# Identity matmuls into the projection bank during the first attention

## The chip, the cores and the metric

One Trainium2 chip, one program on all 8 of its cores. The metric is the device time in microseconds of the slowest core. Every core runs the same instructions on different data; where one kernel is timed several times, the median is given.

## The reference, cut to what matters

Two transformer-like layers, each with a mixer and a feed-forward part, and a layer norm after each of the four. The input is 2 sequences of 512 tokens by 256. The change touches only the first mixer, a causal attention with 16 heads of width 16:

```python
qkv = jnp.einsum('bsh,oh->bso', hidden_states, w_qkv)        # 16 heads of 16
scores = jnp.einsum('bhqd,bhkd->bhqk', q, k) * scale
scores = jnp.where(causal, scores, jnp.finfo(scores.dtype).min)
probs = jax.nn.softmax(scores, axis=-1)
attn = jnp.einsum('bhqk,bhkd->bhqd', probs, v)
return jnp.einsum('bsh,oh->bso', attn, w_o)
...
x = _layernorm(x + _L0_attn_ref(x, L0_attn_w_qkv, L0_attn_w_o), axis=-1)
```

After it come a second attention with rotary embedding and 16 heads of 128, a mixture of experts, a state-space scan and a second mixture of experts. None of them changes.

## The kernel before, in words

The first attention (the code calls it stage A) works on 512 tokens in 4 tiles of 128. The 16 heads form 4 groups of 4. A step is one head of one token tile, so there are 64 steps; they are taken two at a time, as 32 pairs `u`, 8 to a group (`g = u // 8`, `at = u % 8`). Within a group the token tiles go from 0 to 3, so a pair is 128 columns wide at `at` 0 and 1 and 512 wide at `at` 6 and 7.

Each engine has its own instruction queue in program order, and semaphores tie the queues together. For pair `u`:

- TensorE runs `scores(u)`: keys by queries in two parts (L353) and the causal mask by an identity matmul (L356).
- VectorE takes the row maximum of both heads, `a_nmax` (L540).
- ScalarE takes the exponential and its sum, `a_pr` (L480).
- TensorE transposes it two pairs later, `turn(u - 2)` (L365); VectorE copies the first head's half out of PSUM (L547) and ScalarE the second's (L471).
- TensorE multiplies by the values every second pair, `weigh` (L380), into bank `ob`.

TensorE's order in a pair is `scores(u)`, `turn(u - 2)`, then `weigh`, then at most one of `inverse_sums`, `queries(g + 1)` and `keys(g + 1)`, which make the 1/sum factors at `at` 2 and the next group's queries (L312, `at` 3) and keys (L320, `at` 5). The last three share one PSUM bank, `xb`, bank 7, called the projection bank here. Its users take turns, and the semaphore `a_xb_out` counts the contents taken out of it: queries and sums by ScalarE, keys by VectorE (L504, L506). `queries_turn`, `keys_turn` and `sums_turn` give the count at which the bank is free for that user. `sc` are banks 0 to 3, where scores lie.

`scores(u)` waits for the exponentials of pair `u - 2` (`a_exp`), `turn(u)` for the exponentials of pair `u` and for both copies of pair `u - 1` (`a_prT_dve`, `a_prT_act`). After pair 31 two more pair numbers finish the transposes and weighings, then `out_project_ready` (L390) and L423 multiply by the output weights, and VectorE adds the residual into `pre` (L564), which ends the part that the change can touch.

`keep_busy(pe, dst, n)` is a helper that exists in the kernel before: it issues `n` matmuls of the bf16 identity, by itself four times over, 512 columns each, into a bank that nobody reads (its line is L168). Other stages use it 126 times in all; stage A uses it only after its last projection.

Of the kernel before, what the change touches and what calls it, by code (L numbers as in the profile page):

```python
# [64 lines left out]
def build_program(nc, a, out):  # L65
    top = ExitStack()
    with top:
# [5 lines left out]
        def sem(name):  # L73
            if name not in sems:
                sems[name] = top.enter_context(nc.semaphore(name))
            return sems[name]
# [88 lines left out]
        def keep_busy(pe, dst, n):  # L165

            for _ in range(n):
                pe.matmul(dst[:, :], ident_bf[:, :], ident_bf[:, :].unsqueeze(1).to_broadcast([P, NT, P]),  # L168
                          start=True, stop=True)
# [61 lines left out]
        with lay:  # L231
# [18 lines left out]
            sc, tp, ob, xb = bank[0:4], bank[4:6], bank[6], bank[7]  # L250
            PAIRS_A = A_STEPS // 2
            A_GPAIRS = A_GSTEPS // 2

            def rows(h):
                return slice(A_ROWS * h, A_ROWS * (h + 1))

            def pair(u):

                return u // A_GPAIRS, u // 2 % NT, (2 * (u % 2), 2 * (u % 2) + 1)

            def width(u):
                return (pair(u)[1] + 1) * P

            def sc_of(u, n):
                return sc[2 * (u % 2) + n]

            def queries_turn(g):

                return (0, 4)[g] if g < 2 else 3 * g + 1
# [7 lines left out]
            def sums_turn(g):  # L277
                return 3 * g + 6 if g < A_GROUPS - 1 else 3 * g + 4

            with nc.Block() as blk:  # L280
# [23 lines left out]
                def _(pe):  # L304
                    def queries(g):
                        if g == 0:
                            pe.wait_ge(sem("a_w0"), 16)
                            pe.wait_ge(sem("a_x"), 48)
                        else:
                            pe.wait_ge(sem("a_xb_out"), queries_turn(g))  # L310
                        for kt in range(KD):
                            ins = pe.matmul(xb, wqkv[:, g, 0, kt, :], xT[:, kt, :], start=(kt == 0), stop=(kt == KD - 1))  # L312
                        ins.then_inc(sem("a_xb_in"), 1)

                    def keys(g):
                        dst = xb if g else tp[0]
                        if g:
                            pe.wait_ge(sem("a_xb_out"), keys_turn(g))
                        for kt in range(KD):
                            ins = pe.matmul(dst, wqkv[:, g, 1, kt, :], xT[:, kt, :], start=(kt == 0), stop=(kt == KD - 1))  # L320
                        ins.then_inc(sem("a_xb_in"), 1)
# [12 lines left out]
                    def inverse_sums(g):  # L334
                        pe.wait_ge(sem("a_rwide"), g + 1)
                        pe.wait_ge(sem("a_xb_out"), sums_turn(g))
                        for i in range(NT):
                            ins = pe.transpose(xb[:, i * P:(i + 1) * P],
                                               rwide[:, i * A_G:(i + 1) * A_G, :].rearrange("p h d -> p (h d)"), ident[:, :])
                        ins.then_inc(sem("a_xb_in"), 1)  # L340

                    def scores(u):
                        g, i, heads = pair(u)
                        if u % A_GPAIRS == 0:
                            pe.wait_ge(sem("a_q"), g + 1)
                            pe.wait_ge(sem("a_k_lo"), g + 1)
                        if u >= 2:

                            pe.wait_ge(sem("a_exp"), 2 * (u - 1))
                        w = width(u)  # L350
                        for k, first in ((k_h, True), (k_l, False)):
                            for n, h in enumerate(heads):
                                pe.matmul(sc_of(u, n)[:, 0:w], qT[g % 2][rows(h), i * P:w], k[g % 2][rows(h), 0:w],  # L353
                                          start=first, stop=False)
                        for n in range(2):
                            ins = pe.matmul(sc_of(u, n)[:, i * P:w], ident_bf[:, :], mask_bf[:, :], start=False, stop=True)  # L356
                        ins.then_inc(sem("a_scores"), 1)

                    def turn(u):
                        pe.wait_ge(sem("a_exp"), 2 * u + 2)  # L360
                        for n, taken in enumerate(("a_prT_dve", "a_prT_act")):
                            if u >= 1:
                                pe.wait_ge(sem(taken), u)
                            for j in range(pair(u)[1] + 1):
                                ins = pe.transpose(tp[n][:, j * P:(j + 1) * P],  # L365
                                                   pr[(2 * u + n) % 6][:, j * P:(j + 1) * P], ident[:, :])
                            ins.then_inc(sem("a_turned"), 1)

                    def weigh(e):

                        g, i = e // NT, e % NT
                        pe.wait_ge(sem("a_prT_dve"), 2 * e + 2)
                        pe.wait_ge(sem("a_prT_act"), 2 * e + 2)
                        if e == 0:
                            pe.wait_ge(sem("a_xb_out"), values_turn(1) + 1)
                        if i == 0 and g:
                            pe.wait_ge(sem("a_out"), g)
                        for j in range(i + 1):
                            for h in range(A_G):
                                ins = pe.matmul(ob[rows(h), i * P:(i + 1) * P], val[:, j, A_G * g + h, :],  # L380
                                                prT[(A_G * e + h) % (2 * A_G)][:, j * P:(j + 1) * P],
                                                start=(j == 0), stop=(j == i))
                        ins.then_inc(sem("a_weighed"), 1)

                    def out_project_ready(t):

                        pe.wait_ge(sem("a_exp"), A_STEPS)
                        pe.wait_ge(sem("a_out"), A_GROUPS - 1)
                        for g in range(A_GROUPS - 1):
                            pe.matmul(bank[t][:, 0:D], attT[:, g, t * P:(t + 1) * P], wo[:, g, :],  # L390
                                      start=(g == 0), stop=False)
# [7 lines left out]
                    for u in range(PAIRS_A + 3):  # L399
                        g, at = u // A_GPAIRS, u % A_GPAIRS  # L400
                        if u < PAIRS_A:
                            scores(u)
                        if 2 <= u < PAIRS_A + 2:
                            turn(u - 2)
                        if u == PAIRS_A + 2:
                            pe.wait_ge(sem("a_late"), 144)
                            out_project_ready(0)
                        if u >= 4 and u % 2 == 0:
                            weigh((u - 4) // 2)
                        if at == 2 and 0 < g < A_GROUPS:  # L410
                            inverse_sums(g - 1)
                        if at == 3 and g < A_GROUPS - 1:
                            queries(g + 1)
                        if at == 5 and g < A_GROUPS - 1:
                            keys(g + 1)
# [182 lines left out]
        with lay:  # L598
# [12 lines left out]
            sc, tp, ob, xb = bank[0:2], bank[2:4], bank[4], bank[5:8]  # L611
# [1332 lines left out]
```

## Time and profile before

| | us |
|---|---|
| kernel before, median of 3 runs | 466.94 |
| lowest and highest of them | 465.46, 466.96 |
| the profiled execution's own time | 465.96 |
| its span, slowest core (core 7) | 464.2 |
| its span, fastest core (core 0) | 458.2 |
| granted TensorE clock, mean over the span, core 7 | 0.988 |
| the same on core 0 | 0.999 |

The time is the span of the slowest core and 1.8 us around it. The profile's page is of core 7; rows of other cores are named as such. In a timeline row the columns are start, duration, engine, line, operation, tiles, count and, in brackets, the idle time of that engine before the row and what ended it; the durations of matmuls in a row include the tail of the last one, so what TensorE needs for a piece is better read from one start to the next. In the table by stretches each engine's busy time is followed by its instruction count, and PEclk is the granted clock as a share of 2.4 GHz: 1.00 is 2.4 GHz and 0.50 is 1.2 GHz.

### The profile page before, as it was taken

The numbers are of one execution on the slowest core, as the hardware profiler recorded it, in microseconds if no ns is written. First come the engines' busy times: TensorE is split into PE (matmuls) and PEld (weight loads), VectorE is DVE, ScalarE is ACT, GpSimd is POOL, SyncE is SP. The second block draws the span as 40 slices with busy tenths as digits, with TensorE's granted clock in tenths as the row PEclk, the third lists the DMA queues.
The fourth block names the chain that finished last, engine by engine and source line by source line (L and its number), as shares of the span: only waits on it lengthen the run. The fifth ranks groups of instructions, "written<-read, shape, count | busy, mean of one in ns | idle before, by whom it ended". The sixth has DMA issues, their size and how long they took to land. (4 is left out here: it accounts for less than half of the span.)

```text
span 464.2 us, 7773 instructions; the slowest of 8 cores (458.2 to 464.2 us)
## 1 busy us (share of the span) xinstructions
PE 426.8 (92%) x2584; PEld 307.8 (66%) x2584; DVE 290.8 (63%) x765; ACT 297.7 (64%) x697; POOL 200.3 (43%) x189
## 2 busy tenths in 40 slices
PE   3989898889789999999999899999989898899996
PEld 1556556565667878788878788769765465655454
DVE  0475666646884867757767220557757889998422
ACT  1577576821587898988997662067436999994121
POOL 2000000040897877787786310113410799995000
PEclk9999898999999999999999999999999999999999
DMA  7900000002244211102100000050010297000000
GB/s 189 266 3 1 2 1 1 1 1 74 64 119 132 68 55 38 47 24 91 47 0 4 0 1 0 1 196 2 1 48 0 92 297 248 0 2 0 0 3 11
DMA packets 15916, 24.76 MB, mean 53 GB/s; under 512 B 4431, under 2 KB 8419, under 8 KB 15620
## 3 DMA queue, kind: packets, MB, share of 16 engines
q1 hardware_dynamic: 15876, 24.26, 17.3%
q8 instruction: 21, 0.34, 0.3%
q14 instruction: 19, 0.16, 0.1%
HBM read 24.11 MB, written 0.14 MB: 52 GB/s over the span
## 5 line engine op out<-in xcount | busy, mean ns | idle before, releaser
L908 DVE CUSTOM_DVE_ANT_0 psum<-psum,b_future 128x128 f32<-128x128 f32 (+1 forms) x64 | 32.0, 499 | 50.3 <-PE psum L696 49.0
L887 DVE SCALAR_TENSOR_TENSOR b_part<-psum,b_bqk,b_rope 64x512 f32<-64x512 f32 x64 | 48.0, 750 | 2.3
L947 POOL TENSOR_TENSOR b_qk_l<-b_qk,b_qk_h 128x512 fp32r<-128x512 f32 x32 | 40.7, 1287 | 19.6 <-ACT b_qk_h L818 19.1
L939 POOL TENSOR_TENSOR b_qk<-b_part 128x512 f32<-128x512 f32 x32 | 41.0, 1294 | 16.2 <-DVE b_part L887 16.1
L1529 ACT ACTIVATE c_decays<-c_reach,c_nega 128x512 f32<-128x512 f32 x64 | 43.7, 715 | 1.7 <-DVE c_hs L1651 0.2
L833 ACT ACTIVATE b_pr<-psum,b_nmax 128x128 f32<-128x128 f32 (+1 forms) x64 | 34.0, 531 | 16.8 <-DVE b_nmax L908 16.8
L1408 PEld LDWEIGHTS psum<-ident,c_scaled 128*128 128x128 f32 x256 | 27.4, 141 | 21.1 <-POOL c_scaled L1700 14.0
L540 DVE TENSOR_REDUCE a_nmax<-psum 128x2 f32<-128x256 f32 (+3 forms) x32 | 26.3, 821 | 21.2 <-PE psum L356 20.8
L1408 PE MATMUL psum<-ident,c_scaled 128*128 128x128 f32 x256 | 35.0, 279 | 4.9 <-POOL c_scaled L1700 2.5
L480 ACT ACTIVATE a_pr<-psum,a_nmax 128x128 f32<-128x128 f32 (+3 forms) x64 | 33.2, 525 | 5.9 <-DVE a_nmax L540 5.4
L838 ACT ACTIVATE b_pr<-b_pr,b_rsum 128x128 f32<-128x128 f32 (+1 forms) x64 | 36.0, 562 | 0.0
L585 POOL TENSOR_TENSOR b_wqk_l<-b_wqk,b_wqk_h 128x512 fp32r<-128x512 f32 x2 | 2.5, 1268 | 74.4 <-ACT b_wqk_h L491 74.4
L1642 DVE SCALAR_TENSOR_TENSOR c_decays<-c_decays,psum 128x384 f32<-128x384 f32 x64 | 33.3, 522 | 1.4 <-PE psum L1408 1.4
L168 PE MATMUL psum<-ident_bf 128*128 128x512 bf16 x126 | 30.3, 379 | 2.0 <-DVE pre L564 1.7
L734 PE MATMUL psum<-b_wo,b_attT 128*128 128x256 f32 x128 | 29.6, 380 | 1.2 <-ACT b_attT L811 1.2
L365 PE MATMUL psum<-ident,a_pr 128*128 128x128 f32 x160 | 26.3, 299 | 4.6 <-DVE a_prT L547 4.5
L1700 POOL TENSOR_SCALAR c_scaled<-c_duT,c_bT 128x512 f32<-128x512 f32 x45 | 30.4, 693 | 0.0
L1651 DVE TENSOR_TENSOR_SCAN c_hs<-c_decays,c_h,psum 128x128 f32<-128x128 f32 x64 | 29.9, 468 | 0.0
L694 PE MATMUL psum<-b_qk_h 128*128 128x128 f32 (+1 forms) x64 | 24.9, 390 | 3.6 <-POOL b_qk_l L947 3.6
L704 PE MATMUL psum<-ident,b_pr 128*128 128x128 f32 x160 | 27.9, 272 | 0.0
L662 PE MATMUL psum<-xh,b_wqk_h 128*128 128x512 f32 x64 | 25.8, 404 | 1.4 <-POOL b_wqk_l L953 1.0
L734 PEld LDWEIGHTS psum<-b_wo,b_attT 128*128 128x128 f32 x128 | 23.7, 190 | 4.3 <-issue 1.4
(256 smaller groups left out, 1134.2 us busy)
## 6 DMA issues: line engine op xcount, KB each, us to landing
b_wqk<-in_b_wqk SPq DMA_DIRECT2D x16, 256.0 KB, 3.0
d_up<-in_d_wup SPq DMA_DIRECT2D x8, 512.0 KB, 12.7
b_wv<-in_b_wv SPq DMA_DIRECT2D x8, 256.0 KB, 2.7
b_wo<-in_b_wo SPq DMA_DIRECT2D x1, 2048.0 KB, 10.6
d_dn<-in_d_wdn SPq DMA_DIRECT2D x8, 256.0 KB, 12.9
a_wqkv<-in_a_wqkv SPq DMA_DIRECT2D x4, 384.0 KB, 5.8
b_rope<-in_b_rope SPq DMA_DIRECT2D x1, 1024.0 KB, 9.0
m_up<-in_m_wup SPq DMA_DIRECT2D x4, 256.0 KB, 2.9
```

The costliest lines, as they stand in the source:

```text
L480: act.activation(pr[s % 6][:, 0:w], sc_of(u, n)[:, 0:w], ACT.Exp, bias=nmax[:, s:s + 1], scale=1.0, accum_out=ssum[:, s:s + 1]).then_inc(s ...
L734: ins = pe.matmul(op[t][:, 0:D], attT[:, h, t * P:(t + 1) * P], wo[:, h, :], start=(h == 0), stop=(h == B_H - 1))
L833: act.activation(pr[s % (LAG + 1)][:, 0:w], sc[s % 2][:, 0:w], ACT.Exp, bias=nmax[:, s:s + 1], scale=-1.0, accum_out=ssum[:, s:s + 1]).the ...
L838: act.activation(p, p, ACT.Copy, scale=rsum[:, s - 1:s]).then_inc(sem("b_pr"), 1)
L887: ins = v.scalar_tensor_tensor(out=t[lo:lo + half_p, 1, :], in0=xb_of(h, c)[hi:hi + half_p, :], scalar=bqk[lo:lo + half_p, c, 1, h:h + 1], ...
L908: v.tensor_tensor_reduce(out=x, in0=x, in1=future[:, S - w:S], scale=1.0, scalar=-LEAST, op0=ALU.add, op1=ALU.min, accum_out=nmax[:, s:s + ...
L939: pool.tensor_tensor(qk[c][:, :], part[c][:, 0, :], part[c][:, 1, :], ALU.add).then_inc(sem("b_qk"), 1)
L947: pool.tensor_tensor(qk_l[h % 2][c][:, :], qk[c][:, :], qk_h[h % 2][c][:, :].bitcast(F32), ALU.subtract).then_inc(sem("b_qk_lo"), 1)
L1408: ins = pe.transpose(driven(q)[:, j * P:(j + 1) * P], scaled[n % 2][:, j, m * P:(m + 1) * P], ident[:, :])
L1529: act.activation(decayed(q)[:, :], reach[:, m, :], ACT.Exp, scale=nega[:, m, n:n + 1]).then_inc(sem("c_da"), 1)
L1642: v.scalar_tensor_tensor(out=e, in0=e, scalar=1.0, in1=driven(q)[:, 0:PAST], op0=ALU.mult, op1=ALU.mult, accum_out=h0[:, q:q + 1]).then_in ...
L1700: pool.tensor_scalar(scaled[n % 2][:, j, :], duT[:, j, :], bT[:, j, n:n + 1], 0.0, ALU.mult, ALU.add).then_inc(sem("c_scaled_pool"), 1)
```

## The change

Between `scores(u)` and `turn(u - 2)`, TensorE now issues identity matmuls at some pairs. Four go into `sc[3]` at pair 0 and two into the projection bank at each of the pairs 1 and 2. Three go into the projection bank at `at` 6 and 7 of every group (pairs 6, 7, 14, 15, 22, 23, 30, 31), three at `at` 0 (pairs 8, 16, 24, 32) and three at each of the pair numbers 33 and 34. That makes 4 + 4 + 24 + 12 + 6 = 50. Ahead of each batch into the projection bank stands a wait on `a_xb_out`, so that its previous content has been taken. At `at` 6 and 7 that previous content is the next group's keys, in the last group the sums of the group before.

```diff
                         if u < PAIRS_A:
                             scores(u)
+                        if u == 0:
+                            keep_busy(pe, sc[3], 4)
+                        elif u <= 2:
+                            pe.wait_ge(sem("a_xb_out"), queries_turn(1))
+                            keep_busy(pe, xb, 2)
+                        elif at >= A_GPAIRS - 2:
+                            pe.wait_ge(sem("a_xb_out"), sums_turn(g))
+                            keep_busy(pe, xb, 3)
+                        elif at == 0 or u > PAIRS_A:
+                            pe.wait_ge(sem("a_xb_out"), sums_turn(g - 1))
+                            keep_busy(pe, xb, 3)
                         if 2 <= u < PAIRS_A + 2:
                             turn(u - 2)
```

On TensorE, at the first three pairs of the stage (L353 and L356 are the scores, L168 the identity matmuls, L365 the transposes):

```order
+L168 MATMUL psum<-ident_bf 128x512 x4
 L353 MATMUL psum<-a_k_h,a_qT 128x128 x2
 L353 MATMUL psum<-a_k_l,a_qT 128x128 x2
 L356 MATMUL psum<-mask_bf,ident_bf 128x128 x2
+L168 MATMUL psum<-ident_bf 128x512 [waits a_xb_out]
+L168 MATMUL psum<-ident_bf 128x512
 L353 MATMUL psum<-a_k_h,a_qT 128x256 [waits a_exp]
```

Nothing is moved; the second pair's scores now stand behind four identity matmuls and the third pair's behind two more.

On TensorE, at pair 6, where the first group's last token tile begins and the keys of the second group have just been issued:

```order
 L353 MATMUL psum<-a_k_l,a_qT 128x512 x2
 L356 MATMUL psum<-mask_bf,ident_bf 128x128 x2
+L168 MATMUL psum<-ident_bf 128x512 [waits a_xb_out]
+L168 MATMUL psum<-ident_bf 128x512 x2
 L365 MATMUL psum<-ident,a_pr 128x128 [waits a_prT_dve,a_exp]
 L365 MATMUL psum<-ident,a_pr 128x128 x2
```

The transposes of pair 4 now stand behind the wait and behind three identity matmuls. Pairs 7 and 8 get the same insertion, and so do the later groups.

## Rows read from the trace of the kernel before

**Rows 1.** Spans and mean granted clock by core, three of the eight.

```profile
core 0: 458.2 us, clock 0.999
core 2: 463.7 us, clock 0.989
core 7: 464.2 us, clock 0.988
```

**Rows 2.** Stretches of core 7, then of core 2 (columns as explained above).

```profile
33.20:36.40 3.20, 2.88 (x28) 2.52 (x32) 1.20 (x3) 2.10 (x8) 0.00 (x0) 0.50 0.01 3
...
74.20:77.40 3.20, 3.20 (x32) 2.51 (x32) 0.86 (x2) 2.10 (x9) 0.00 (x0) 0.50 0.00 0
...
122.30:125.50 3.20, 3.20 (x9) 2.62 (x9) 0.61 (x4) 2.41 (x7) 3.20 (x3) 0.50 0.30 82
```

**Rows 3.** Timeline of VectorE, first maximum and first residual sum: core 0.

```profile
16.42 0.43 DVE L540 TENSOR_REDUCE a_nmax<-psum 128x2 f32<-128x256 f32 x1 [1.61 <-PE psum L356]
...
94.37 0.42 DVE L564 TENSOR_TENSOR pre<-psum,res 128x256 f32<-128x256 f32 x1 [0.89 <-PE psum L423]
```

**Rows 4.** The same two of core 7.

```profile
18.02 0.42 DVE L540 TENSOR_REDUCE a_nmax<-psum 128x2 f32<-128x256 f32 x1 [1.61 <-PE psum L356]
...
100.38 0.42 DVE L564 TENSOR_TENSOR pre<-psum,res 128x256 f32<-128x256 f32 x1 [0.89 <-PE psum L423]
```

**Rows 5.** The same two of core 2.

```profile
17.99 0.42 DVE L540 TENSOR_REDUCE a_nmax<-psum 128x2 f32<-128x256 f32 x1 [1.61 <-PE psum L356]
...
98.61 0.42 DVE L564 TENSOR_TENSOR pre<-psum,res 128x256 f32<-128x256 f32 x1 [0.89 <-PE psum L423]
```

**Rows 6.** Timeline of TensorE, core 7: a batch of 15 identity matmuls after stage A.

```profile
107.74 3.40 PE L168 MATMUL psum<-ident_bf 128*128 128x512 bf16 x15
```

**Rows 7.** Timeline of core 0, stage's start: ScalarE takes values; TensorE.

```profile
15.84 0.66 ACT L447 ACTIVATE a_val<-psum 128x256 f32<-128x256 f32 x2 [1.07 <-PE psum L330]
...
16.32 0.33 PE L353 MATMUL psum<-a_k_h,a_qT 32*128 32x128 f32 x2
...
17.74 0.39 PE L353 MATMUL psum<-a_k_h,a_qT 32*128 32x256 f32 x2 [0.77 <-ACT a_pr L480]
...
19.54 0.41 PE L365 MATMUL psum<-ident,a_pr 128*128 128x128 f32 x2 [0.20 <-DVE a_prT L547]
```

**Rows 8.** Timeline of core 0, all engines, pairs 6 to 9 (first group change).

```profile
26.18 0.50 PE L353 MATMUL psum<-a_k_h,a_qT 32*128 32x512 f32 x2
...
26.96 0.82 PE L365 MATMUL psum<-ident,a_pr 128*128 128x128 f32 x6
27.01 0.69 DVE L506 TENSOR_TENSOR a_k_l<-psum,a_k_h 128x512 fp32r<-128x512 f32 x1
...
28.29 0.49 PE L353 MATMUL psum<-a_k_h,a_qT 32*128 32x512 f32 x2
...
29.68 0.84 PE L365 MATMUL psum<-ident,a_pr 128*128 128x128 f32 x6 [0.44 <-DVE a_prT L547]
...
30.69 0.33 PE L353 MATMUL psum<-a_k_h,a_qT 32*128 32x128 f32 x2 [0.17 <-ACT a_pr L480]
...
31.94 1.06 PE L365 MATMUL psum<-ident,a_pr 128*128 128x128 f32 x8 [0.59 <-DVE a_prT L547]
...
33.73 0.33 PE L353 MATMUL psum<-a_k_h,a_qT 32*128 32x128 f32 x2
...
34.42 0.42 DVE L540 TENSOR_REDUCE a_nmax<-psum 128x2 f32<-128x256 f32 x1 [1.12 <-PE psum L356]
```

**Rows 9.** Timeline of core 0, TensorE, end of the stage: transposes and output projection.

```profile
82.90 0.82 PE L365 MATMUL psum<-ident,a_pr 128*128 128x128 f32 x6
...
84.93 1.07 PE L365 MATMUL psum<-ident,a_pr 128*128 128x128 f32 x8 [1.21 <-DVE a_prT L547]
...
86.72 1.09 PE L365 MATMUL psum<-ident,a_pr 128*128 128x128 f32 x8
...
87.65 1.46 PE L390 MATMUL psum<-a_wo,a_attT 128*128 128x256 f32 x6
```

## The prediction

> **What bounds the kernel now.** The metric is the slowest core, so I read the spans of the cores first [rows 1]. The cores do the same work, yet core 0 spans 458.2 us and core 7 spans 464.2 us, and the mean granted clock goes with it: 0.999 against 0.988. The table by stretches then shows where. Core 7 has a granted clock of 0.50, the 1.2 GHz level, in three stretches of stage A, at 33.2 to 36.4, at 53.7 to 56.9 and at 74.2 to 77.4 (the first and the last stand in [rows 2]); core 0 has none. Each of the three lies where the first pairs of a new head group are scored. Before the first of them TensorE had been idle in short pieces, the longest like the 0.44 and 0.59 us in the same place on core 0 [rows 8]; it was waiting for VectorE's copies.
>
> What one costs comes from two landmarks, the first row maximum and the first residual sum. On core 0 they lie 94.37 - 16.42 = 77.95 us apart [rows 3], on core 7 100.38 - 18.02 = 82.36 us [rows 4]. Three slow stretches thus cost 4.41 us, or **1.47 us each**. Core 2 needs 98.61 - 17.99 = 80.62 us [rows 5], 2.67 more than core 0. It also has a slow stretch behind stage A, at 122.3 [rows 2]: from the residual sum to the end of its span it needs 463.7 - 98.61 = 365.1 us where core 0 needs 458.2 - 94.37 = 363.8 us. So that late one costs **1.3 us**. The change cannot remove it.
>
> At full clock, then, stage A is bound by a chain that passes between the engines. TensorE's queue is in order, and at pair 9 VectorE waits 1.12 us for it [rows 8].
>
> **The change part by part.** It adds 50 identity matmuls, in 17 batches, and 16 waits to TensorE's queue. It adds no DMA and nothing to the other queues, and removes nothing; what it may take away is the slow clock.
>
> *The price of one.* A batch of 15 lasts 3.40 us [rows 6]. The last one's tail in it is some 0.40 us by my estimate; (3.40 - 0.40) / 14 = 0.214 us from one to the next, and 3.40 / 15 = 0.227 if the tail is left in. I take 0.214. Three cost 0.64 us, two 0.43, four 0.86, all 50 10.7 us of TensorE's queue.
>
> The Trainium skill (TensorE: Matmul & The Clock Gate, Back-to-back issue gap) gives about 131 ns per matmul of 512 columns for a sustained stream of weight loads and matmuls. By it the 50 would be 50 x (0.214 - 0.131) = 4.2 us cheaper; the batch of fifteen, which is such a stream in this kernel, does not bear that out.
>
> *The start, pairs 0 to 2.* The wait of pair 1 is for the values, taken by 15.84 + 0.66 = 16.50 us on core 0 [rows 7], while TensorE gets there at about 17.8: it costs nothing. Scores of pair 1 started at 16.32 and now start at 17.18. They take 0.59, the next batch 0.43, so the scores of pair 2 start at 18.20 in place of 17.74: 0.77 us of idle time there took in the rest. With two more identity matmuls the transposes of pair 0 slip by 0.9 and the scores of pair 3 end at about 20.0, where the transposes of pair 1 started at 19.54 after an idle 0.20 [rows 7]. **Cost 0.5 us.**
>
> *A group change, pairs 6 to 9.* Pair 6's scores are issued from 26.18 and the queue is free at 26.96 [rows 8]. Now TensorE must see the next keys taken. VectorE ends L506 at 27.01 + 0.69 = 27.70, counts up after its own wait, and with the 0.14 to 0.20 us that a handover takes here TensorE resumes at 27.90: **0.94 us of new waiting**, in front of transposes that were ready. Three matmuls, 28.54. Then the old pieces by their old distances: transposes of pair 4 0.76, `weigh` 0.57, so the scores of pair 7 start at 29.87 against 28.29, 1.6 late. Their own 0.78 and 0.64 of identity put the transposes of pair 5 at 31.3 (29.68 before, where 0.44 idle time gave something back). 0.77 more and the scores of pair 8 start at 32.1 against 30.69; 0.59 and 0.64 more, and the transposes of pair 6 start at 33.3 against 31.94, the 0.59 of idle time there being used up. The scores of pair 9 follow 1.79 later, as before, at 35.1 against 33.73: **1.4 us late**.
>
> Behind the waiting TensorE are queued the transposes of pair 4, so VectorE's and ScalarE's copies of them, and ScalarE's exponentials of pair 6 behind its copy. I followed them too: they slip by 0.9 to 1.4 us and none comes later than TensorE. At pair 9 VectorE waited for TensorE already, so nothing takes the 1.4 us back. Three group changes: **4.1 us** at 1.37 each. The bounds are 0, if VectorE's own work between pairs 6 and 9 hid it all, and 0.94 + 9 x 0.214 = 2.9 each, if nothing were hidden. I take the value of the chain, since it is built from starts in one trace.
>
> *The end, pairs 30 to 34.* There are no keys to wait for. Fifteen identity matmuls, 3.2 us. The first six make the transposes of pair 29 start 1.3 late, from 82.90 to 84.2. Before those of pair 30 there were 1.21 us of idle time [rows 9], but part of it goes with the copies that slip too, and they start at 85.7 against 84.93. Then follow 0.64 before the transposes of pair 31 (86.72 to 88.1) and 0.64 before the output projection, from 87.65 to 89.7. From there TensorE is dense to the end of the stage. **Cost 2.0 us**, bounds 1.3 (the last two batches alone) and 3.2.
>
> *The slow clock.* The inserted matmuls lie in or beside the pairs where it fell, in nine batches and twenty-seven matmuls over three group changes. I take it that the three stretches of core 7 and both of core 2 go. That gives back 4.4 and 2.7 us.
>
> *Sum.* The additions come to 0.5 + 4.1 + 2.0 = **6.6 us on every core**, whether it had a slow stretch or not. Core 7: 464.2 - 4.4 + 6.6 = 466.4. Core 2: 463.7 - 2.7 + 6.6 = 467.6, with its late slow stretch kept. Core 0: 458.2 + 6.6 = 464.8. The three latest to start lie within 0.3 us of each other once stage A is even, so whichever of them also has a late slow stretch sets the time. With 1.8 us around the span that is 469.4. The runs before had a median 1.0 above the profiled execution, partly by slow stretches that would now be gone; I add 0.1 for it. **Forecast 469.5 us**, 0.55% over 466.94.
>
> **The rivals.**
>
> *No late slow stretch on a late core.* Stage A ends about 6.6 us later in each core's own time, and whether the clock falls behind it depends on where the idle time before 122 us comes to lie. Two of eight cores had one before. If none of the latest cores has it, core 7 sets the time: 466.4 + 1.8 = 468.2, or 469 with a later start like that of the median run. This counts as no change.
>
> *Faster: VectorE sets the pace of the group change.* Between pairs 6 and 8 VectorE takes the keys, two maxima of 1024 columns, a copy and the joined queries with hardly a pause. If its chain decided where pair 9 starts, TensorE's additions would be hidden, and only the start and some of the end would remain, 0.5 + 1.3. Core 7: 464.2 - 4.4 + 1.8 = 461.6, time 463.4. It is decided at pair 9: were VectorE's wait for TensorE there gone, this would hold, but it is 1.12 us before the change [rows 8]. Its chance, 0.08, also holds any other way in which the matmuls cost far less than the 0.214 us of [rows 6]. The rule of the Trainium skill above (TensorE: Matmul & The Clock Gate, Back-to-back issue gap) would be such a way: 2.4 us in place of 6.6 at the least, and the time 464.0 without a late slow stretch.
>
> *The slow clock stays.* The new wait for the keys is itself 0.94 us of idle time at each group change, more than any pause there before, and it lies ahead of the batch. If a core still falls once or twice there, it pays 1.47 each time on top: 469.5 + 1.5 = 471.0, at most 472.4. The change would then not do what its name says. Against it stand 0.64 us of dense matmuls at each of three pairs in a row.
>
> **How the numbers follow.** Forecast 0.44, no late slow stretch 0.35, faster 0.08, slow clock stays 0.13. The measurement can tell about 0.5% from no change, 2.3 us: slower is above 469.3, faster below 464.6. The forecast's own spread of about 1 us puts a little over four fifths of it above 469.3, the third case is all slower, and the second is nearly all no change. That makes slower 0.51, same 0.41, faster 0.08. The range leaves out the faster case and the worst of the slow clock: 466.9 to 471.3, from the group change at 1.0 us instead of 1.4 without a late stretch (468.2 - 1.2 = 467.0) to one slow stretch kept.
>
> **What would show it.** In the changed profile: granted clock 1.00 on every core from 20 to 95 us; first maximum to first residual sum 84.5 us on every core (77.95 + 6.6); in the timeline of a group change, TensorE idle close to 0.9 us in front of the first identity matmul of pair 6 and none before pairs 7 and 8; 0.64 us from a batch's start to the next instruction; from one group's first maximum to the next's 1.4 us more than before. The forecast is wrong if that last distance has not grown, if the slow clock is still there, or if batches go faster than 0.214 us a matmul.

## The result, and the profile after

| | kernel before | changed kernel |
|---|---|---|
| median, us | 466.51 (6 runs) | 469.26 (6 runs) |
| ratio to before, with its 95% interval | | 1.0054, 1.0041 to 1.0067 |
| profiled execution's own time | 465.96 | 469.28 |
| span of the slowest core | 464.2 (core 7) | 467.5 (core 5) |
| span of the fastest core | 458.2 (core 0) | 466.0 (core 3) |

The change makes the kernel 0.5% slower. One of its six runs, at 517.57 us, had the four cores of one die at a mean granted clock of 0.85 to 0.90, and the ratio leaves that run out. The spans of the cores and their mean granted clocks, which answer to [rows 1], tell a part of the story at once:

```profile
core 0: 466.6 us, clock 0.996
...
core 3: 466.0 us, clock 0.996
...
core 5: 467.5 us, clock 0.996
...
core 7: 466.5 us, clock 0.995
```

Before, the cores lay between 458.2 and 464.2 us and their clocks between 0.988 and 0.999. Now all eight lie within 1.5 us of each other. The even spread is what the change brought, but they have met above the slowest core of before. The table by stretches of core 0, then one late stretch of core 5 (columns as in [rows 2]):

```profile
20.00:95.00 75.00, 72.62 (x705) 45.36 (x703) 48.95 (x82) 51.27 (x163) 1.04 (x1) 1.00 0.05 15
120.00:134.00 14.00, 10.14 (x43) 7.91 (x41) 10.76 (x25) 8.72 (x23) 11.47 (x10) 0.88 0.06 22
```

```profile
126.20:129.40 3.20, 3.20 (x10) 2.70 (x9) 0.51 (x3) 2.39 (x7) 3.20 (x3) 0.50 0.24 82
```

From 20 to 95 us the granted clock is 1.00 on every core, so the slow stretches of stage A are gone. From 120 to 134 us it is 0.88 on every core: all eight now have a late slow stretch, where two of eight had one before. The landmarks of VectorE on core 0, which answer to [rows 3], with the maxima of pairs 9 and 17 between them, each the second pair of its group, and that of pair 17 in the kernel before on core 0:

```profile
17.54 0.43 DVE L551 TENSOR_REDUCE a_nmax<-psum 128x2 f32<-128x256 f32 x1 [1.61 <-PE psum L356]
...
37.17 0.42 DVE L551 TENSOR_REDUCE a_nmax<-psum 128x2 f32<-128x256 f32 x1 [1.12 <-PE psum L356]
...
57.20 0.42 DVE L551 TENSOR_REDUCE a_nmax<-psum 128x2 f32<-128x256 f32 x1 [1.12 <-PE psum L356]
...
101.32 0.42 DVE L575 TENSOR_TENSOR pre<-psum,res 128x256 f32<-128x256 f32 x1 [0.89 <-PE psum L434]
```

```profile
53.29 0.43 DVE L540 TENSOR_REDUCE a_nmax<-psum 128x2 f32<-128x256 f32 x1 [1.12 <-PE psum L356]
```

First maximum to first residual sum is 101.32 - 17.54 = **83.78 us** against 77.95 before at full clock: the additions cost stage A 5.83 us, on every core the same within 0.02. From pair 9 to pair 17 it is 57.20 - 37.17 = 20.03 us against 53.29 - 34.42 = 18.87, so **the change adds 1.16 us to a group change**. VectorE waits for TensorE 1.12 us at pair 9 as it did before, so nothing took the delay back.

TensorE at the first group change on core 0, which answers to [rows 8]:

```profile
28.45 0.28 PE L356 MATMUL psum<-mask_bf,ident_bf 128*128 128x128 bf16 x2
...
29.42 0.82 PE L168 MATMUL psum<-ident_bf 128*128 128x512 bf16 x3 [0.69 <-DVEq L520]
...
30.08 0.82 PE L365 MATMUL psum<-ident,a_pr 128*128 128x128 f32 x6
...
31.40 0.49 PE L353 MATMUL psum<-a_k_h,a_qT 32*128 32x512 f32 x2
...
32.19 0.81 PE L168 MATMUL psum<-ident_bf 128*128 128x512 bf16 x3
...
34.07 0.81 PE L168 MATMUL psum<-ident_bf 128*128 128x512 bf16 x3
...
34.72 1.04 PE L365 MATMUL psum<-ident,a_pr 128*128 128x128 f32 x8
```

The first batch waits 0.69 us for VectorE to take the keys; L520 is where VectorE counts up `a_xb_out`. A batch of three takes 30.08 - 29.42 = 0.66 and 34.72 - 34.07 = 0.65 us. The idle times of 0.44 and 0.59 us of before, which stood ahead of the transposes, are gone: identity matmuls fill them and run on past their end.

The difference of the two profiled executions, by slowest core: the first maximum 0.60 us later (18.62 on core 5 against 18.02 on core 7), which lies ahead of everything that the change adds; stage A 83.79 against 82.36, 1.43; from there to the end 365.08 against 363.80, 1.28. The sum is 3.31, and 467.49 - 464.18 = 3.31.

### The profile page after: what moved, and what is told of

It is laid out like the page before. It is cut to its first block and busy times, and to the rows that moved or that the text cites. A ratio compares the mean times of both kernels' runs of the same rounds, so it can differ in the third digit from the quotient of the medians.

```text
span 467.5 us, 7873 instructions; the slowest of 8 cores (466.0 to 467.5 us)
## 1 busy us (share of the span) xinstructions
PE 433.3 (93%) x2634; PEld 310.6 (66%) x2634; DVE 291.4 (62%) x765; ACT 296.7 (63%) x697; POOL 200.2 (43%) x189
## 5 line engine op out<-in xcount | busy, mean ns | idle before, releaser
L168 PE MATMUL psum<-ident_bf 128*128 128x512 bf16 x176 | 43.9, 379 | 4.1 <-DVEq L520 2.1
L491 ACT ACTIVATE a_pr<-psum,a_nmax 128x128 f32<-128x128 f32 (+3 forms) x64 | 33.1, 525 | 2.8 <-DVE a_nmax L551 2.5
L168 PEld LDWEIGHTS psum<-ident_bf 128*128 128x128 bf16 x176 | 16.0, 98 | 20.5 <-issue 2.9
L482 ACT ACTIVATE a_prT<-psum 128x128 f32<-128x128 f32 (+3 forms) x32 | 14.0, 439 | 20.7 <-PE psum L365 20.6
```

The costliest lines, as they stand in the source:

```text
L491: act.activation(pr[s % 6][:, 0:w], sc_of(u, n)[:, 0:w], ACT.Exp, bias=nmax[:, s:s + 1], scale=1.0, accum_out=ssum[:, s:s + 1]).then_inc(s ...
```

## The experiments

Ten kernels ran. Six of them (late_hold, before_late_hold, lean, lean_start, lean_one and wait_start_late) carry 8 identity matmuls at the late place, in the second attention. That edit was the same each time:

```diff
                     FIRST = NT * (B_H - 2)
+                    keep_busy(pe, bank[4], 8)
                     for s in range(B_STEPS):
```

**late_hold: the change, and the late place filled.** It is the changed kernel with the edit above.

> The changed kernel plus 8 identity matmuls (into bank 4, nobody reads them) ahead of the first scores of the second attention, where TensorE is idle for 2.13 us in the changed kernel. Theory: stage A costs 5.83 us more and the clock that falls behind it at about 124 us on every core costs another 1.4 us; 8 x 0.214 = 1.7 us of matmuls fit into the idle time and hold the clock, so the distance from the first residual sum to the end goes from 365.2 back to 363.8 us and the time from 469.3 to 467.9. Rival: the late slow stretch is set off by something else than that idle time and stays, time 469.3.

Measured: 467.61 us, ratio 1.0034 (1.0021 to 1.0047). Its cores need 363.80 to 363.98 us from the first residual sum to the end, and none has a late slow stretch. TensorE at that place in the changed kernel, core 0, and then in late_hold, core 4:

```profile
123.50 0.33 PE L705 MATMUL psum<-b_qk_h 128*128 128x128 f32 x1 [2.13 <-POOL b_qk_l L958]
...
124.80 0.76 PE L673 MATMUL psum<-xh,b_wqk_h 128*128 128x512 f32 x1 [0.35 <-POOL b_wqk_l L964]
```

```profile
121.57 1.90 PE L168 MATMUL psum<-ident_bf 128*128 128x512 bf16 x8
123.88 0.33 PE L705 MATMUL psum<-b_qk_h 128*128 128x128 f32 x1 [0.41 <-POOL b_qk_l L959]
...
125.17 0.47 PE L673 MATMUL psum<-xh,b_wqk_h 128*128 128x512 f32 x1 [0.34 <-POOL b_wqk_l L965]
```

TensorE waits 2.13 us for GpSimd there and the same projection matmul then lasts 0.76 us where it lasts 0.47 with the gap filled. So with the idle time filled the clock holds. From the residual sum to the end that is worth 1.0 to 1.5 us by core, and in the time 1.65 us by the medians, 0.9 by the ratios. The fill is free, because 0.41 us of idle time is still left. The idle time alone does not make the clock fall, though. It is there on all eight cores of the kernel before, of which six kept 2.4 GHz; core 0 was one of them:

```profile
116.55 0.33 PE L694 MATMUL psum<-b_qk_h 128*128 128x128 f32 x1 [2.14 <-POOL b_qk_l L947]
...
117.84 0.47 PE L662 MATMUL psum<-xh,b_wqk_h 128*128 128x512 f32 x1 [0.34 <-POOL b_wqk_l L953]
```

**before_late_hold: the late place alone.**

> The kernel before plus the same 8 identity matmuls ahead of the first scores of the second attention, and nothing in stage A. Theory: cores with three slow stretches in stage A had no late one, so the slowest core is hardly touched, time 465.5 to 466.5 (ratio 0.998 to 1.000). Rival: late slow stretches made the runs around 467 of the kernel before, then the spread narrows to 465.5 and the ratio is 0.997 or less.

Measured: 466.27 us, ratio 0.9995 (0.9978 to 1.0012). The theory holds. Four of its cores had three slow stretches in stage A, at spans of 463.2 to 464.2 us. In the kernel before, the two cores with three of them, 1 and 7, had no late one and spanned 464.1 and 464.2 us. So there stage A sets the time, and filling the late place alone changes nothing.

**lean: 15 identity matmuls in place of 50.** It is the kernel before with five identity matmuls at each group change, behind waits that have long been met there, and with the late place filled.

```diff
+                        if 7 <= u < PAIRS_A - 1 and (at == A_GPAIRS - 1 or at == 0):
+                            pe.wait_ge(sem("a_xb_out"), sums_turn(g if at else g - 1))
+                            keep_busy(pe, xb, 2 if at else 3)
```

> Identity matmuls in stage A only where TensorE was idle after the keys had been taken: 2 at the last pair of each group and 3 at the first pair of the next (15 in all in place of 50, none at the start, none at the end of the stage), with the 8 of the late place. Theory: idle time of 0.44 and 0.59 us hides nearly all, at most 0.2 us each group, and the clock holds: every core 78.0 to 78.6 us from first maximum to first residual sum, no slow stretch, slowest span about 460.5, time 462.3, ratio 0.991. Rival: 5 per group change don't hold the clock, one or more cores keep slow stretches of 1.47 us each, and the start shows them too (core 2 had one before at 19.8): time 464 to 466.

Measured: 462.69 us, ratio 0.9924 (0.9901 to 0.9948). On the six cores without a slow stretch the stage takes 77.95 to 77.98 us, that of the kernel before at full clock: the 15 matmuls are free. No core has a slow stretch at a group change. That is no luck of one execution: in all 39 executions of the kernel before that ran beside the experiments at least one core had a mean granted clock of 0.989 or less, as three slow stretches make it, while in the four of lean no core was below 0.996. Two of the eight cores in its profile have a slow stretch at the start, as the stretch of core 1 shows:

```profile
19.80:23.00 3.20, 3.20 (x13) 1.85 (x12) 1.78 (x4) 2.49 (x10) 0.00 (x0) 0.50 0.86 300
```

They are the slowest two, 460.7 and 460.5 us. The theory was right on the group changes and left out the start, which the rival had.

**no_keys_wait: all 50, without the wait for the keys.** The batch at `at` 6 goes into a score bank, so it waits for the exponentials of the pair before it, which free that bank.

```diff
-                        elif at >= A_GPAIRS - 2:
+                        elif at == A_GPAIRS - 2:
+                            pe.wait_ge(sem("a_exp"), 2 * u)
+                            keep_busy(pe, sc_of(u + 1, 0), 3)
+                        elif at > A_GPAIRS - 2:
```

> The changed kernel, but the batch at the last-but-one pair of a group goes into the next pair's score bank, which is free by then, in place of the projection bank; so TensorE no longer waits for VectorE to take the keys. All 50 identity matmuls stay. Theory: of the 1.15 us that a group change costs, the wait is the larger part: group change 0.35 us, last group unchanged, stage A 81.4 us in place of 83.8, time 466.9 with a late slow stretch, 465.5 without. Rival: the matmuls themselves are the cost (9 x 0.214 per group change less 0.8 of idle time) and the stage stays at 83 us or more, time 468.5 or more.

Measured: 468.13 us, ratio 1.004 (1.0025 to 1.0055), against the 466.9 expected. VectorE's maxima of pairs 9 and 17 on core 1:

```profile
35.31 0.42 DVE L554 TENSOR_REDUCE a_nmax<-psum 128x2 f32<-128x256 f32 x1 [1.12 <-PE psum L356]
...
54.48 0.43 DVE L554 TENSOR_REDUCE a_nmax<-psum 128x2 f32<-128x256 f32 x1 [1.12 <-PE psum L356]
```

54.48 - 35.31 = 19.17 us: the matmuls alone add 0.30 to a group change, close to the 0.35 expected. The time missed because of the last group, which I had called unchanged. There the new wait for exponentials is not yet met, TensorE idles 0.52 us ahead of the batch of pair 30, and three of eight cores fall to half clock just there. TensorE and the stretch, core 0 (the view of TensorE ends before the batch's third matmul):

```profile
83.39 1.04 PE L168 MATMUL psum<-ident_bf 128*128 128x512 bf16 x2 [0.52 <-ACT a_pr L494]
```

```profile
83.40:86.60 3.20, 3.20 (x21) 2.09 (x25) 1.29 (x2) 0.43 (x2) 0.00 (x0) 0.50 0.00 0
```

Those three cores need 83.4 us for the stage, the others 81.9, and they are the three slowest in the execution. The same 0.52 us stand ahead of that batch on the cores that kept the clock. That the wait brings the slow stretch is read from its place; no run takes this one wait away by itself.

**wait_only: the wait without the matmuls.**

```diff
+                        if at == A_GPAIRS - 2 and g < A_GROUPS - 1:
+                            pe.wait_ge(sem("a_xb_out"), sums_turn(g))
```

> The kernel before plus only the wait for the keys at the last-but-one pair of the first three groups, no identity matmul. The two parts of a group change have now been seen together (1.15 us) and the matmuls without the wait (0.28 us). Theory: the wait idles TensorE for 0.8 to 0.9 us ahead of the transposes, but alone it fits into the idle time that follows (0.44, 0.17 and 0.59 us), so it costs 0 to 0.1 us a group change; the sum of the parts is then far less than the two together, because both use up the same idle time. Rival: the wait costs its own 0.87 us, group to group 19.8 us in place of 18.89 on a core at full clock. Slow stretches of stage A stay, time 466 to 467 by the theory, 469 by the rival.

Measured: 463.01 us, ratio 0.9935 (0.9919 to 0.995). VectorE, core 1, pairs 9 and 17, and the stretch from 28 to 95 us:

```profile
36.14 0.42 DVE L542 TENSOR_REDUCE a_nmax<-psum 128x2 f32<-128x256 f32 x1 [1.12 <-PE psum L356]
...
55.10 0.42 DVE L542 TENSOR_REDUCE a_nmax<-psum 128x2 f32<-128x256 f32 x1 [1.12 <-PE psum L356]
```

```profile
28.00:95.00 67.00, 61.55 (x666) 40.93 (x666) 44.47 (x75) 46.10 (x142) 0.00 (x0) 1.00 0.01 2
```

The wait costs 55.10 - 36.14 - 18.87 = 0.09 us a group, as expected. What I did not expect is the time. I had written that the slow stretches of stage A stay, at 466 to 467 us; not one of eight cores has one at a group change, and in the four executions no core's mean clock was below 0.995. What is left are one slow stretch at the start, on core 0, and a late one on five cores. TensorE does no more work than before:

```profile
29.47 0.88 PE L365 MATMUL psum<-ident,a_pr 128*128 128x128 f32 x6 [0.69 <-DVEq L511]
...
33.66 1.06 PE L365 MATMUL psum<-ident,a_pr 128*128 128x128 f32 x8 [0.62 <-DVE a_prT L549]
```

Its idle time has only moved: the 0.44 and 0.17 us behind the scores of pair 7 [rows 8] are gone, 0.69 us stand ahead of the transposes of pair 4, and the 0.59 us ahead of those of pair 6 are 0.62.

**no_end: the change without its last 15.** The two conditions were narrowed, so that pair numbers 30 to 34 get neither wait nor matmul.

```diff
-                        elif at >= A_GPAIRS - 2:
+                        elif at >= A_GPAIRS - 2 and u < PAIRS_A - 2:
...
-                        elif at == 0 or u > PAIRS_A:
+                        elif at == 0 and u < PAIRS_A:
```

> The changed kernel without the 15 identity matmuls and the 5 waits of the pair numbers 30 to 34. Theory: stage A loses the 1.9 us that the end adds and keeps 0.5 at the start and 1.15 for each of three group changes, 81.9 us from first maximum to first residual sum, and no slow stretch comes in stage A, since no core had one at its end before. The late one depends on where the idle time behind the stage falls and may be on few cores now. Time 467.4 with it, 466.0 without. Rival: the end needs the matmuls, and some cores get a slow stretch at 85 to 93 us, stage 83.4 us there, time 468.5.

Measured: 466.69 us, ratio 1.0007 (0.9997 to 1.0017). Stage A takes 81.88 to 81.91 us on all cores and has no slow stretch, as the theory had it, to 0.02 us. Three cores had the late one, at spans of 464.9, 464.7 and 463.8 us; the time lies between the two that were given. So the end's matmuls cost 1.9 us and held no clock in stage A.

**lean_no_late: lean without the late place.**

> The 15 identity matmuls at the group changes alone, without the 8 of the late place. Theory: stage A is as in the run lean, and the late slow stretch comes back on some cores (2 of 8 had it in the kernel before), at 1.3 us: time 462.7 to 464.0, a wider spread than lean. Rival: with stage A at its old length the late place is safe and the time is that of lean, 462.7.

Measured: 463.86 us, ratio 0.9946 (0.993 to 0.9963), 1.2 us above lean by the medians, though the two intervals overlap a little. Six of eight cores have a late slow stretch. The slowest, core 1, has one at the start as well and needs 365.03 us from the residual sum to the end, where a core without a late one needs 363.8. Once the slow stretches of the group changes are gone, the late one counts; the rival, that a stage of the old length is safe, is out.

**lean_start: lean, and four at the start.**

```diff
+                        if u == 1 or u == 3:
+                            pe.wait_ge(sem("a_xb_out"), queries_turn(1))
+                            keep_busy(pe, xb, 3 if u == 1 else 1)
...
```

> The run lean with 3 identity matmuls at pair 1 and 1 at pair 3 as well, where TensorE was idle for 0.77 and 0.20 us, into the projection bank. Theory: they cost nothing and keep the clock through the start, where two of eight cores had a slow stretch at 19.7 and 20.8 in lean, of 1.2 and 1.6 us: stage 77.9 to 78.2 us on all cores, no slow stretch anywhere, slowest span 459.8, time 461.5, ratio 0.990. Rival: four are too few, and one or two cores keep the one at 20, time 462.7 as lean.

Measured: 462.04 us, ratio 0.9911 (0.9897 to 0.9926). TensorE of core 5 at the first group change, and the landmarks of VectorE on that core:

```profile
30.59 0.59 PE L168 MATMUL psum<-ident_bf 128*128 128x512 bf16 x2
31.19 0.85 PE L365 MATMUL psum<-ident,a_pr 128*128 128x128 f32 x6
32.20 0.33 PE L353 MATMUL psum<-a_k_h,a_qT 32*128 32x128 f32 x2 [0.17 <-ACT a_pr L486]
...
32.70 0.81 PE L168 MATMUL psum<-ident_bf 128*128 128x512 bf16 x3
33.45 1.06 PE L365 MATMUL psum<-ident,a_pr 128*128 128x128 f32 x8
```

```profile
17.93 0.42 DVE L546 TENSOR_REDUCE a_nmax<-psum 128x2 f32<-128x256 f32 x1 [1.61 <-PE psum L356]
...
95.90 0.42 DVE L570 TENSOR_TENSOR pre<-psum,res 128x256 f32<-128x256 f32 x1 [0.89 <-PE psum L429]
```

The two batches lie where [rows 8] showed 0.44 and 0.59 us of idle time, and the stage takes 95.90 - 17.93 = 77.97 us. No core has a slow stretch anywhere before its last instructions. Its slowest span is 459.7 us.

**lean_one and wait_start_late: how little is enough.** The first has one matmul per batch at the group changes in place of 2 and 3. The second keeps the start of lean_start and, at the group changes, only the wait of wait_only.

> The run lean_start with a single identity matmul at the last pair of each group and at the first of the next, in place of 2 and 3 (10 in stage A in place of 19). Theory: the clock was close to being held in the kernel before, since most cores at full clock passed the same places, so a small addition is enough: no slow stretch at the group changes, time 462.0 as lean_start. Rival: the clock needs the larger dose, slow stretches of 1.47 us at group changes come back on some cores, time 463.5 to 466.

> The kernel before plus the 4 identity matmuls of lean_start at the stage's start and the 8 of the late place, and at the group changes only the wait for the keys, no matmul. In the run wait_only no core of eight fell at a group change, although nothing was added there but idle time ahead of the transposes. Theory: it is where TensorE's idle time lies, not how much work it gets, that decides at the group changes; the wait alone holds there again, stage 78.2 us, time 462.3. Rival: eight cores of one execution were luck, and slow stretches at 33, 53 and 74 us come back on some cores, time 464 to 466.

Measured: lean_one 461.74 us, ratio 0.9888 (0.9866 to 0.9909); wait_start_late 462.32 us, ratio 0.9901 (0.988 to 0.9922). Neither has a slow stretch on any core, in stage A or late. The stage takes 77.95 to 77.98 us in the first and 78.16 to 78.20 in the second, which is 0.23 more, three times the 0.08 us of the wait. In the four executions of each no core's mean clock was below 0.998, so the bare wait was no luck of one execution, and the larger dose is not needed. lean_one and lean_start cannot be told apart by their intervals; either **beats both kernels**, by about 1% against the kernel before.

## Why the prediction was right, point by point

- **The forecast**, 469.5 us and 0.55% slower: 469.26 and 0.54%. The time is right to 0.3 us, and the terms behind it are less exact than that.
- **The price of a slow stretch, 1.47 us each:** it holds at the group changes, where one cost 1.5 to 1.6 us in the other traces, and the slow stretches of stage A went on all cores. Elsewhere the price is another: 1.2 to 1.7 us at the start, 0.7 to 1.5 at the late place.
- **One identity matmul, 0.214 us:** three took 0.65 to 0.66, so 0.22 each. The 131 ns of the Trainium skill (TensorE: Matmul & The Clock Gate, Back-to-back issue gap) would have made them cheaper; these batches do not show it.
- **The start, 0.5 us:** it measured 0.49. From the first maximum to that of pair 4 the changed kernel needs 6.53 us against 6.04.
- **The group change, 1.37 us: mis-sized.** It measured 1.16. The chain was the right one, and its pieces were a little shorter. The wait took 0.86 us and not 0.94 (the batch starts at 29.42, the queue was free 0.78 after the scores' start at 27.78). The scores of pair 8 take 0.49 us, from 33.58 to 34.07, and not 0.59. The rest went in smaller steps. Three group changes make 0.6 us, most of the 0.8 by which 6.6 exceeded the measured 5.83.
- **The end, 2.0 us:** 5.83 - 0.49 - 3 x 1.16 = 1.86, and no_end got back 1.9.
- **The late slow stretch: right in the time, wrong in its reach.** The step "so whichever of them also has a late slow stretch sets the time" took it as kept on core 2, as one of two. It is on all eight cores. The 1.3 us assumed and the 1.28 measured on the slowest core agree, and late_hold shows that without the idle time in the second attention there is none. Why it came on all eight cores stays open. That idle time is as long in the kernel before, and the longer stage A is not the reason by itself: six of eight cores have the late one in lean_no_late with the stage at its old length, three of eight in no_end with 3.9 us more.
- **What holds the clock: assumed, and only half of it.** The text said that the inserted matmuls take the slow stretches away, and a rival feared that the new wait brings them back. At the group changes the wait alone holds the clock as well as the matmuls alone do (wait_only; no_keys_wait and lean). Which of the two does it in the changed kernel stays open, since either is enough.
- **The bounds of a group change,** nothing hidden or everything hidden: the parts do not add. The wait alone costs 0.09 us, the matmuls alone 0.30, together 1.16. Both live on the same idle time of the kernel before. The rows give it as 0.44, 0.17 and 0.59 us; read from when the queue was free to the next start it is 1.6. Nine matmuls, 9 x 0.22 = 2.0 us, use it up and 0.3 or 0.4 more, so the 0.86 us of the wait then come on top in full.

The terms' errors have opposite signs: 0.8 us too much for stage A, and 0.6 us that the slowest core of the profiled execution started later than assumed. That the later start made up for most of the first is luck.

## What to carry to other kernels

Matmuls that only keep the clock up belong where the engine already waits: fifteen of them were free in idle times of 0.44 and 0.59 us, and fifty cost 5.8 us, put in ahead of ready work and in part behind a wait that was not yet met. Look at what such a batch must wait for before choosing its bank, and at the next idle place behind it, since a slow stretch that is gone in one stage lets another set the time. Where the slowest core sets the metric, a cost paid by all cores is worth a slow stretch only if it is cheaper than what the slowest one loses: here 5.83 us against 4.41.

## What the runs showed of the hardware that I had not expected

- The granted clock can be held without any more work. The bare wait put 0.69 us of TensorE's idle time at an earlier place, and with it eight cores of eight kept 2.4 GHz through the group changes in two kernels, where in the kernel before three of eight had fallen to 1.2 GHz.
- A single identity matmul of 0.2 us per batch, two per group change, was enough in lean_one, where lean had five.
- The clock fell after short pauses. On core 7 of the kernel before TensorE was idle for 0.77 us ahead of 19.3 us. From there to the first slow stretch at 33.1 its longest idle time was 0.44 us, and one of 0.59 us was under way when the clock fell. In no_keys_wait an idle time of 0.52 us stood right before one.
- The length of a pause does not decide it alone. The same pauses stand on the cores that kept 2.4 GHz, 0.69 us in wait_only and 2.14 us at the late place among them, and which cores fall changes from one execution of a kernel to the next: core 0 of the kernel before had a mean clock of 0.999 in the profiled execution and 0.988 in another.
